# The experts' stage: slots found by one-hot products, tokens fetched and results scattered by each slot's indirect transfers

## The diff under test

The tokens stay in order: the normalised ones are stored plainly to DRAM as they become ready. Each token's slot is split into a block of 128 (`places`) and a lane in it (`on_lane`), both as one-hots in bf16; 32 products of them summed in PSUM give for each slot whether it is taken, its token's tile and its token's lane. From these come, for each slot, the row to fetch (`source`, 0 for an empty slot) and the row to write (`target`, a spare row for an empty slot). Each slot tile fetches its 256 tokens with two indirect gathers and writes its results with two indirect scatters, so that the results lie in token order and are read back with four plain loads. The buffer of zeros and the doubling of `x` on GpSimd go; `alpha` is halved instead, and the last epsilon is a quarter.

```diff
@@ -1372,12 +1373,16 @@
         x = S.sb("x", [P, NTILE, D])
         xn = S.sb("xn", [P, NTILE, D])
         xT = [S.sb(f"xT{i}", [P, DC, T]) for i in range(2)]
-        zero = S.sb("zero", [P, D])
+        bounds = S.sb("bounds", [P, NSUB + 1]); lanes = S.sb("lanes", [P, P]); lane = S.sb("lane", [P, 1]); spare = S.sb("spare", [P, NSUB]); tile_no = S.sb("tile_no", [P, NTILE])
+        places = S.sb("places", [P, 3, NTILE, NSUB], BF16)
+        high_part = S.sb("high_part", [P, NTILE]); low_part = S.sb("low_part", [P, NTILE])
+        token_f = S.sb("token_f", [P, NSUB]); free_f = S.sb("free_f", [P, NSUB]); target_f = S.sb("target_f", [P, NSUB])
+        source = S.sb("source", [P, NSUB], I32); target = S.sb("target", [P, NSUB], I32)
         aff = S.sb("aff", [P, NTE]); eq = S.sb("eq", [P, NTE]); own = S.sb("own", [P, NTE]); ownb = S.sb("ownb", [P, NTE], BF16)
         best = S.sb("best", [P, NTILE]); pick = S.sb("pick", [P, NTILE]); alpha = S.sb("alpha", [P, NTILE])
         count = S.sb("count", [P, NTE]); cum = S.sb("cum", [P, NTE]); over = S.sb("over", [P, NTE]); pos = S.sb("pos", [P, NTE])
         tiles = S.sb("tiles", [P, NE]); ends = S.sb("ends", [P, NE]); base = S.sb("base", [P, NE])
-        slot_f = S.sb("slot_f", [P, NTILE]); slot = S.sb("slot", [P, NTILE], I32)
+        slot_f = S.sb("slot_f", [P, NTILE])
         past = S.sb("past", [1, NSLOT * NE]); eid_f = S.sb("eid_f", [1, NSLOT]); eid = S.sb("eid", [1, NSLOT], I32)
         stats = S.sb("stats", [P, NTILE, 6]); mv = S.sb("mv", [P, NTILE, 2]); sd = S.sb("sd", [P, NTILE]); rstd = S.sb("rstd", [P, NTILE])
         off = S.sb("off", [P, NTILE])
...
@@ -1436,12 +1442,13 @@
             for b in range(NBATCH):
                 sp.dma_start(x[:, TT * b:TT * b + TT, :], x_in[b].rearrange("(n p) d -> p n d", p=P)).then_inc(s_x[b], 16)
             for dst, src in ((upper_f[:, :], W["upper"]), (rev[:, :], W["rev"]), (not_first[:, :], W["not_first"]),
-                             (firsts[:, :], W["firsts"]), (numbers[:, :], W["numbers"])):
+                             (firsts[:, :], W["firsts"]), (numbers[:, :], W["numbers"]), (bounds[:, :], W["bounds"]),
+                             (lanes[:, :], W["lanes"]), (lane[:, :], W["lane"]), (spare[:, :], W["spare"]), (tile_no[:, :], W["tile_no"])):
                 sp.dma_start(dst, src).then_inc(s_c, 16)
 
-            sp.wait_ge(s_zero, 1)
-            slots = sorted_d.rearrange("(n p) d -> p n d", p=P)
-            sp.dma_start(slots, zero[:, :].unsqueeze(1).broadcast_to([P, NSLOT * SUB, D])).then_inc(s_zd, 16)
+            for b in range(NBATCH):
+                sp.wait_ge(s_xn, TT * b + TT)
+                sp.dma_start(normed_d.rearrange("(n p) d -> p n d", p=P)[:, TT * b:TT * b + TT, :], xn[:, TT * b:TT * b + TT, :]).then_inc(s_nd, 16)
 
             def expert_of(j):
                 return sp.value_load(eid[0:1, bass.ds(j, 1)], min_val=0, max_val=NE - 1)
...
@@ -1469,11 +1474,15 @@
                     hold(sp, s_rv, 4 * j + 4, s_passed)
                     load_first(e, i)
                 hold(sp, s_ys, j + 1, s_passed)
-                sp.dma_start(result_d[bass.ds(j * TS, TS), :].rearrange("(n p) d -> p n d", p=P), ys[i][:, :, :]).then_inc(s_yd[i], 16)
                 if second:
                     load_second(e, i)
 
             slot_tiles(sp, tile)
+            for i in range(2):
+                sp.wait_ge(s_yd[i], 16 * SUB * ((NSLOT + 1 - i) // 2))
+            sp.wait_ge(s_nd, 16 * NBATCH)
+            for gr in range(NGR):
+                sp.dma_start(xn[:, GRP * gr:GRP * (gr + 1), :], result_d.rearrange("(n p) d -> p n d", p=P)[:, GRP * gr:GRP * (gr + 1), :]).then_inc(s_g[gr], 16)
             for gr in range(NGR):
                 sp.wait_ge(s_fy, GRP // 2 * (gr + 1))
                 sp.wait_ge(s_fya, GRP // 2 * (gr + 1))
@@ -1483,36 +1492,32 @@
 
         @block.gpsimd
         def _(pool):
-            nc.gpsimd.memset(zero[:, :], 0.0).then_inc(s_zero, 1)
-
-            pool.wait_ge(s_slot, 1)
-            pool.wait_ge(s_zd, 16)
-            pool.wait_ge(s_xn, NTILE)
-            for t in range(NTILE):
-                nc.gpsimd.indirect_dma_start(out=sorted_d[:, :], out_offset=bass.IndirectOffsetOnAxis(ap=slot[:, t:t + 1], axis=0),
-                                             in_=xn[:, t, :], in_offset=None).then_inc(s_sc, 16)
-            pool.wait_ge(s_sc, 16 * NTILE)
-
-            def load_slots(j, i):
-                pool.dma_start(xs[i][:, :, :], sorted_d[bass.ds(j * TS, TS), :].rearrange("(n p) d -> p n d", p=P)).then_inc(s_xs[i], 16)
-
-            for i in range(2):
-                load_slots(i, i)
-
-            nc.gpsimd.tensor_tensor(out=x[:, :, :], in0=x[:, :, :], in1=x[:, :, :], op=ALU.add).then_inc(s_x2, 1)
-
-            def tile(j, turn, i, following, second):
-                if second:
-                    hold(pool, s_t, j + 1, s_passed_pool)
-                    load_slots(j + 2, i)
-
-            slot_tiles(pool, tile)
-
-            for i in range(2):
-                pool.wait_ge(s_yd[i], 16 * ((NSLOT + 1 - i) // 2) + 16)
-            for t in range(NTILE):
-                nc.gpsimd.indirect_dma_start(out=xn[:, t, :], out_offset=None, in_=result_d[:, :],
-                                             in_offset=bass.IndirectOffsetOnAxis(ap=slot[:, t:t + 1], axis=0)).then_inc(s_g[t // GRP], 16)
+            pool.wait_ge(s_place, 1)
+            nc.gpsimd.tensor_tensor(out=places[:, 1, :, :], in0=places[:, 0, :, :], in1=tile_no[:, :].unsqueeze(2).broadcast_to([P, NTILE, NSUB]),
+                                    op=ALU.mult).then_inc(s_wide, 1)
+
+            def load_slots(j):
+                for n in range(SUB):
+                    nc.gpsimd.indirect_dma_start(out=xs[j % 2][:, n, :], out_offset=None, in_=normed_d[:, :],
+                                                 in_offset=bass.IndirectOffsetOnAxis(ap=source[:, SUB * j + n:SUB * j + n + 1], axis=0)).then_inc(s_xs[j % 2], 16)
+
+            pool.wait_ge(s_nd, 16 * NBATCH)
+            pool.wait_ge(s_source, 1)
+            for j in range(2):
+                load_slots(j)
+            pool.wait_ge(s_target, 1)
+            pool.sem_inc(s_free, 2)
+            for j in range(NSLOT):
+                if j:
+                    pool.wait_ge(s_yd[(j - 1) % 2], 16 * SUB * ((j - 1) // 2 + 1))
+                    pool.sem_inc(s_free, 1)
+                if j + 2 < NSLOT:
+                    pool.wait_ge(s_t, j + 1)
+                    load_slots(j + 2)
+                pool.wait_ge(s_ys, j + 1)
+                for n in range(SUB):
+                    nc.gpsimd.indirect_dma_start(out=result_d[:, :], out_offset=bass.IndirectOffsetOnAxis(ap=target[:, SUB * j + n:SUB * j + n + 1], axis=0),
+                                                 in_=ys[j % 2][:, n, :], in_offset=None).then_inc(s_yd[j % 2], 16)
 
         @block.scalar
         def _(act):
...
@@ -1526,6 +1531,8 @@
             nc.scalar.activation(sd[:, :], sd[:, :], ACT.Sqrt).then_inc(s_sd, 1)
             act.wait_ge(s_best, 1)
             nc.scalar.activation(alpha[:, :], best[:, :], ACT.Sigmoid).then_inc(s_alpha, 1)
+            act.wait_ge(s_place, 1)
+            nc.scalar.activation(places[:, 2, :, :], places[:, 0, :, :], ACT.Identity, scale=lane[:, 0:1]).then_inc(s_lanes, 1)
 
             def tile(j, turn, i, following, second):
                 act.wait_ge(s_sm[i], 16 * turn + 16)
...
@@ -1615,8 +1622,6 @@
             steps.settled()
             steps.did(nc.vector.tensor_reduce(out=slot_f[:, :], in_=te(pos), axis=AX.X, op=ALU.add))
             steps.settled()
-            nc.vector.tensor_copy(slot[:, :], slot_f[:, :]).then_inc(s_slot, 1)
-
             in_tile = [1, NSLOT, NE]
             pastv = past[:, :].rearrange("p (t e) -> p t e", e=NE)
             steps.did(nc.vector.tensor_tensor(out=pastv, in0=ends[0:1, :].unsqueeze(1).broadcast_to(in_tile),
@@ -1627,6 +1632,34 @@
             steps.did(nc.vector.tensor_scalar(eid_f[:, :], eid_f[:, :], float(NE - 1), None, ALU.min))
             steps.settled()
             nc.vector.tensor_copy(eid[:, :], eid_f[:, :]).then_inc(s_eid, 1)
+
+            passed_by = xT[1][:, 0, :].bitcast(BF16)[:, 0:NTILE * (NSUB + 1)].rearrange("p (t s) -> p t s", s=NSUB + 1)
+            on_lane = xT[0][:, :, :].rearrange("p c t -> p (c t)").bitcast(BF16).rearrange("p (t l) -> p t l", l=P)
+            slot_wide = slot_f[:, :].unsqueeze(2)
+            steps.did(nc.vector.tensor_tensor(out=passed_by, in0=slot_wide.broadcast_to([P, NTILE, NSUB + 1]),
+                                              in1=bounds[:, :].unsqueeze(1).broadcast_to([P, NTILE, NSUB + 1]), op=ALU.is_ge))
+            steps.settled()
+            nc.vector.tensor_tensor(out=places[:, 0, :, :], in0=passed_by[:, :, 0:NSUB], in1=passed_by[:, :, 1:NSUB + 1], op=ALU.subtract).then_inc(s_place, 1)
+            steps.did(nc.vector.tensor_reduce(out=high_part[:, :], in_=passed_by, axis=AX.X, op=ALU.add))
+            steps.settled()
```

(62 more changed lines are left out.)

## The computation

```python
aff = x @ centroids.T                      # x normalised, 4096 x 8
assign = jnp.argmax(aff, axis=1)           # each token's expert
alpha = jax.nn.sigmoid(affinity of that expert)
for e in range(8):
    h = _layernorm(xs, ln_g[e], ln_b[e])
    h = jax.nn.relu(h @ w1[e].T + b1[e])
    ye = xs + h @ w2[e].T + b2[e]          # kept where the expert is e
out = alpha * y + (1.0 - alpha) * xs       # back in the tokens' order
x = _layernorm(x + out, axis=-1)
```

## Where the time went without the edit

| what | value |
| --- | --- |
| time, median of 3 | 2327.38 us |
| the profiled execution's own time | 2342.73 us |
| its span from first to last instruction | 2341.1 us |
| last indirect gather issued by POOL | 2322.66 us |
| the end's first group begins on VectorE | 2293.64 us |
| weights of one matrix, from issue to landing | 5.6 to 5.7 us for 1024 KB |
| an output store | 4.9 us for 1024 KB |
| indirect scatter, indirect gather, to landing | 2.5 us, 2.8 us |
| granted TensorE clock, 1900 to 1945 us, and 1962 to 2278 us | 0.50 and 1.00 |

### One profiled run, no edit

How to read it: one execution, slowest core, us unless ns; L and a number is a source line. 1 busy time by engine, 2 the same in 40 slices (tenths; PEclk the granted TensorE clock), 3 DMA queues, 4 the chain that set the end, 5 groups by cost and what they waited for, 6 DMA issues and landing times. The chain is left out here.

```text
span 2341.1 us, 29284 instructions
## 1 busy us (share of the span) xinstructions
PE 1853.6 (79%) x10370; PEld 1238.0 (53%) x10370; DVE 1256.3 (54%) x2124; ACT 970.1 (41%) x2057; POOL 503.6 (22%) x471
## 2 busy tenths in 40 slices
PE   6837999999999059277648999999999437999990
PEld 3414555565554058255424565555554336888880
DVE  3547777766763565335465766766663331222225
ACT  2312766766666025234205666666666100111111
POOL 2330001001010257424211112223123144000005
PEclk9856999999999569679858999999999558999995
DMA  5886332332410523457693333342410534655534
GB/s 173 252 206 107 72 67 51 92 85 50 102 25 19 164 77 106 140 178 224 218 162 73 70 80 84 80 102 65 113 39 19 198 130 128 198 199 189 189 123 144
DMA packets 162979, 280.64 MB, mean 120 GB/s; under 512 B 18480, under 2 KB 100048, under 8 KB 162864
## 3 DMA queue, kind: packets, MB, share of 16 engines
q1 hardware_dynamic: 146448, 237.83, 37.4%
q0 software_dynamic: 10704, 33.30, 4.7%
q10 hardware_dynamic: 5712, 8.00, 1.7%
HBM read 180.49 MB, written 95.96 MB: 118 GB/s over the span
## 5 line engine op out<-in xcount | busy, mean ns | idle before, releaser
L779 ACT ACTIVATE at_probs<-at_bank 128x512 f32<-128x512 f32 (+3 forms) x1536 | 695.1, 493 | 473.8 <-PE at_bank L935 453.8
L824 DVE TENSOR_REDUCE at_mx<-at_bank 128x2 f32<-128x1024 f32 (+3 forms) x640 | 695.6, 1115 | 248.0 <-PE at_bank L895 153.4
L935 PE MATMUL at_bank<-at_qst,at_kst 128*128 128x512 f32 (+3 forms) x1536 | 528.1, 392 | 42.7 <-DMA at_qst<-at_sh 29.2
L895 PE MATMUL at_bank<-at_kst,at_qst 126*128 126x512 f32 (+3 forms) x1536 | 421.2, 373 | 89.7 <-DMA at_qst<-at_page 35.2
L935 PEld LDWEIGHTS at_bank<-at_qst,at_kst 128*128 128x128 f32 x1536 | 271.5, 190 | 319.6 <-ACT at_probs L779 254.3
L895 PEld LDWEIGHTS at_bank<-at_kst,at_qst 126*128 126x128 f32 x1536 | 264.8, 200 | 152.4 <-issue 66.1
L950 PE MATMUL at_bank<-at_probs,at_vaug 128*32 128x512 f32 (+3 forms) x3072 | 329.0, 501 | 0.7
L732 POOL TENSOR_SCALAR at_xr<-at_xr,at_mv,at_rstd 128x256 f32<-128x256 f32 x64 | 77.2, 1222 | 591.1 <-DVE at_rstd L812 591.1
L746 POOL TENSOR_SCALAR_AFFINE_SELECT at_probs<-at_probs 128x512 f32<-128x512 f32 x128 | 81.4, 636 | 501.5 <-ACT at_probs L779 501.5
L1535 ACT ACTIVATE moe_hid<-moe_bank,moe_small 128x256 f32<-128x256 f32 x92 | 38.6, 471 | 338.2 <-PE moe_bank L1728 338.2
L1728 PE MATMUL moe_bank<-moe_xsT,moe_w 128*128 128x256 f32 x736 | 165.5, 384 | 1.2 <-DVE moe_xsT L1637 1.2
(11 more groups left out here) (187 smaller groups left out, 1893.5 us busy)
## 6 DMA issues: line engine op xcount, KB each, us to landing
moe_w<-e_w1T SPq DMA_DIRECT2D x23, 1024.0 KB, 5.7
moe_w<-e_w2T SPq DMA_DIRECT2D x23, 1024.0 KB, 5.6
qk_parts<-pj_nat SPq DMA_DIRECT2D x64, 256.0 KB
v_parts<-pj_values SPq DMA_DIRECT2D x8, 2048.0 KB, 8.5
at_qst<-qk_parts SPq DMA_DIRECT2D x64, 256.0 KB
at_kst<-qk_parts SPq DMA_DIRECT2D x64, 256.0 KB
qk_parts<-pj_nat SPq DMA_DIRECT2D x32, 512.0 KB, 5.6
at_vaug<-v_parts SPq DMA_DIRECT2D x26, 512.0 KB, 6.5
```

Of the source, the lines that this page charges most:

```text
L779: nc.scalar.activation(probs[:, s % 3, j, off:], bank[:, e % 3, off:], ACT.Exp, scale=SCALE).then_inc(s_ex, 1)
L824: nc.vector.tensor_reduce(out=into, in_=src[:, :, 0:nj * w].rearrange("p b (n w) -> p b n w", n=nj), axis=AX.X, op=ALU.max).then_inc(s_rd, 1)
L895: ins = nc.tensor.matmul(dst[:, par, a * w:a * w + w], qst[G % NBUF][0:RMAX, j, qt * P:(qt + 1) * P], kst[G % NBUF][0:RMAX, j, c * BLK:c * ...
L935: nc.tensor.matmul(bank[:, e % 3, off:], kst[G % NBUF][:, j, kt * P:(kt + 1) * P], qst[G % NBUF][:, j, qb * BLK + off:(qb + 1) * BLK], sta ...
```

## Measured

The kernel now needs 1.3% less time.

The changed kernel took 2299.91 us (median of 4, 2299.05 to 2304.86) against 2329.06 us before (median of 4): ratio 0.9872, interval 0.9849 to 0.9894, so 29 us faster, between 25 and 35. The profiled execution of it took 2299.98 us, span 2298.4 us. The forecast was 2296 us with a range of 2286 to 2308.

What follows compares the result with a forecast made beforehand. POOL's rows of 32 indirect transfers were taken to bound the expert stage's front and end, PE its tiles: 2327.4 - 22.3 (front 24.7 less 2.4 for constants) - 9 (end) = 2296 us, range 2286 to 2308.

Steps and rivals of the forecast that it cites:

- The front's terms: Before the slot tiles: 40 us of scatters go, replacement work comes, first transpose at about 1921, 24.7 us earlier.
- three operations on some 1500 elements a partition: Front, on VectorE: three wide comparisons of about 1500 elements, 1.7 us each.
- the 32 products: Front, on PE: 32 bf16 products of 138 columns at the low clock, about 5 us.
- the copies: Front, after the products: 1 us of copies.
- small steps: Front: 1.2 us of small steps with the tile's experts.
- the first two gathers: Front, before the first transpose: two indirect gathers and their landing, 4.1 us.
- The comparison of 4096 elements: Front, on VectorE: one wide comparison, 4.4 us, estimated from 256 elements in 0.42 us.
- The added constants: Stage start: five more constants, 0.47 us each, delay PE's and VectorE's start, 2.4 us back.
- The tiles: Slot tiles: POOL's four indirect transfers take 5 of 14.25 us, gathers land some 10 us early; PE sets pace, nothing changes.
- The rival: Slot tiles: empty slots' row 0 gathers last 12 us longer, PE starves 2 us a tile, about 2342 us; slower 0.04.
- The end: Behind the tiles: group one starts near 2289, VectorE's 8.9 us a group bounds all four; 9.7 us less, 9 counted.
- The forecast sum: Whole kernel: 2327.4 us less 22.3 net at the front and 9 at the end, 2296 us; faster 0.93.

## Review

### Why the prediction was right

- **The main cause.** The kernel is 29 us faster because POOL's long rows of indirect transfers, issued one behind another while PE waits, are gone from in front of the slot tiles, and from behind them. Before, 32 scatters at 1.26 us lay between the slots and the first tile. With 16 of them left out, and half of the tokens with them, the kernel took 2313.3 us in place of 2332.0. With the change's front alone, and its end left as it was, it took 2309.1 us, 22.9 us less, and the stretch from the slots to the first transpose fell from 46.4 to 21.2 us. The Trainium skill's page "DMA: Bandwidth & Descriptors", section "Anatomy of one DMA — SWDGE (gpsimd) path", puts most of a transfer's fixed time, about 2 us, on its completion, and calls the generation of its descriptors small. This trace does not contradict it for one transfer (2.5 us from issue to landing, 0.96 of it the issue), but in a row of 32 the time is the issue, 0.96 us and a gap of 0.30 each, and that does not overlap with the next.
- **The front's terms: forecast 24.7 us less, measured 25.2.** The forecast let the first transpose follow the slots by about 21 us in place of 46 (its terms as listed add up to 20.8, which would be 25.1 less). The sum came out by luck as well, for its errors cancel. Three terms were too large. Of the three operations on some 1500 elements a partition the comparison and the sum took 1.70 and 1.71 us, as forecast, but the subtraction of two bf16 tiles 0.96 us, not 1.7; the 32 products took 3.9 us, not 5; the copies 0.8, not 1. Two were too small: 2.2 us of small steps, not 1.2, because a DVE operation that takes 0.2 us elsewhere took 1.13 us beside POOL's multiplication of 2.66 us; and 5.0 us, not 4.1, from the finished indices over the first two gathers to the transpose. The comparison of 4096 elements took 4.42 us, as forecast. These widths do not scale from 0.42 us for 256 elements alone, as the forecast put it: in proportion that gives 2.5 and 6.7 us. Only with the fixed part that the trace before has in the 0.17 us of an operation on 8 elements does one come to 1.7 and 4.3 us.
- **The added constants: forecast 2.4 us more, measured 2.5 between the two traces and 1.7 in the mean of four traces each.** With only the seven old constants awaited the start came 2.1 us sooner. The mechanism, that PE and DVE await a count that includes constants first read 48 us later, was right, and the match of 2.4 and 2.5 was luck. The five issues take 2.4 us, but an old one took 1.66 us in place of 0.43 in the changed kernel's trace, and the wait behind the last issue, which the forecast took as unchanged, was 4.1 us in place of 5.2. Why it is shorter with twelve constants is not shown.
- **The tiles: forecast unchanged, measured 0.7 us shorter, which is within the spread.** POOL's four indirect transfers a tile fitted beside PE, which was busy 314 of 314 us. The rival, in which gathers of row 0 for the empty slots starve PE, did not come: a late tile's second gather was issued 11.2 us ahead of its transpose (2185.26 to 2196.50), and the gathers of this stretch landed in 4.8 us in the median, and in 5.3 in its last 60 us. So some 6 us were spare, less than the 10 forecast.
- **The end: forecast 9 to 9.7 us less, measured 10.3.** The gain comes in two parts. The first group begins 10.2 us behind the last result in place of 15.0, and the four groups follow at DVE's own 8.8 us in place of the gathers' 10.6. These 10.6 are eight issues of 1.25 us and the delay of two of them, which took 1.07 to 1.28 us in place of 0.95 beside DVE's operations on two SBUF inputs (L1666 before). Put back to gathers alone, with the new front kept, the end took 54.7 us instead of 44.0.
- **What was not the cause.** With the 5888 KB of zeros stored again and `x` doubled again on POOL the kernel took 2297.8 us, a ratio of 0.9845 to the kernel before, no worse than without them (0.9872). This work had lain beside the critical path. Nor was it the traffic of the scatters: in the kernel before they followed each other at the same 1.26 us beside the weights' loads, at 375 GB/s, and behind them, at 105 GB/s.
- **Size.** The forecast sum was 31.3 us less, from a median of three that was 1.7 us lower than the median of four now; the stage's stretches give 33.7 less, and the time 29.2 with an interval of 25 to 35. The differences between these are within the spread between executions. One source of that spread shows in the stage itself: the stretch from the first cast to the slots, where PE transposes and multiplies without pause, took 46.1 us in four of the traces and 37.5 to 37.8 us in the other four, and kernels with the old front and with the new are in both groups. In 20 us of that stretch, the granted clock in the kernel before was 0.50, that is 1.2 GHz:

```profile
1865.00:1885.00 20.00, 20.00 (x97) 20.00 (x95) 8.15 (x43) 6.04 (x10) 0.00 (x0) 0.50 0.16 56
```

and in the kernel with zeros and doubling back 0.78, a mix of 1.2 and 2.4 GHz:

```profile
1865.00:1885.00 20.00, 20.00 (x144) 20.00 (x144) 14.74 (x72) 5.85 (x11) 0.00 (x0) 0.78 0.62 207
```

PE was busy for all of the 20 us in both, and passed 97 and 144 instructions. Just before, with PE as busy, the clock had been above 0.50 in both (0.66 and 0.77 between 1860 and 1865 us). Why it fell back in one execution and stayed up in the other is not shown.

### What to carry to other kernels

Count the indirect transfers that stand in a row while nothing else can run: at 1.26 us an issue (here, for 128 rows each) their number is their cost, and it pays to work out the inverse list once (21 us here, landing included) so that each tile fetches and scatters its own rows beside the matrix products. When the transfers are gone, ask what the next pace is: here DVE's 8.8 us a group took over, so the end gave 10 us and not the 40 us of the gathers. Don't put two-input DVE work beside indirect transfers that set the time (one such comparison added 3.5 us to them here), and count only the constants that an engine needs at its start.

### What the runs showed of the hardware

An indirect transfer whose issue on POOL begins beside a DVE operation with two SBUF inputs is held up until that operation ends: in all four cases it ended 0.84 to 0.87 us behind it, and took 4.49 and 4.75 us in place of 0.96 beside comparisons of 4.41 and 4.43 us. DVE sums of one input, 4.42 and 1.71 us long, held up none. The effect was in the kernel before as well, in its long row of gathers: two of them beside each of the first three groups of DVE's 0.4 us operations on two SBUF inputs took 1.07 to 1.28 us in place of 0.95. It also goes the other way: in the changed kernel a DVE operation on two SBUF inputs of 32 elements took 1.13 us while POOL multiplied two tiles, and ended as that multiplication did (1.13 to 1.21 us in four traces), and it took 0.19 us with that multiplication on DVE.

The Trainium skill's page "SBUF — State Buffer", section "Who interferes with whom", states that a DVE instruction with two SBUF inputs contends with a GpSimd instruction that reads SBUF, and that `tensor_reduce` never does on trn2; these runs agree on both. The same section reports that a `tensor_tensor` did not stall a DMA, and infers the reason; for the issue of an indirect transfer these runs show that it does. Whether it is the transfer's reads of SBUF that are held up is not shown.
